# Pair products of a recommendation tower: operands split for fp32r, or plain fp32 matmuls of 64 rows in the halves of the array

## The chip, the cores and the metric

The kernel runs on one core of a Trainium2 chip (trn2). The metric is the device time of one execution in microseconds (us); three executions of the kernel before took 796.64 us (median), between 795.74 and 796.87.

## The reference

Forty embedding tables are looked up for 1024 samples, 64 numbers each. For each of the 780 pairs of fields i < j a 64x64 matrix W of its own is applied to field i, and the result is multiplied with field j and summed. The 780 sums of each sample and 16 dense numbers go through three layers.

```python
e = jnp.stack([tbl_0[ids[:, 0]], ..., tbl_39[ids[:, 39]]], axis=1)   # 1024 x 40 x 64
viW = jnp.einsum('bpd,pde->bpe', e[:, i_idx, :], W)                  # 780 pairs, 64 x 64 each
z = jnp.einsum('bpe,bpe->bp', viW, e[:, j_idx, :])                   # 1024 x 780
h = jnp.concatenate([z, dense_ctx], axis=1)                          # 1024 x 796
h = jnp.maximum(h @ W_top1 + b_top1, 0.0)                            # 512
h = jnp.maximum(h @ W_top2 + b_top2, 0.0)                            # 256
y = h @ W_top3
```

## The kernel before

The batch is eight tiles of 128 samples. They are worked off in two passes of four tiles (`PASSES`), and a pass has 39 stages: stage m pairs field m with the fields 0 to m-1. In one stage:

- GpSimd gathers field m of each tile of the pass by an indirect DMA (L703), 320 in all.
- SyncE copies that field twice side by side into `twin` (L661), and TensorE transposes it (L866), so that the same 64 numbers stand in the rows 0 to 63 and 64 to 127. ScalarE copies the transposed tile, rounded to fp32r, into the high part of `xsplit` (L738). The low part, what the rounding left, is made by VectorE for the first eight stages (L783), and after that by TensorE, which subtracts the high part in the accumulator (`x_cut`, L875), and ScalarE (L743).
- The weights come twice, in both halves of the rows. ScalarE rounds all 128 rows (L731), and VectorE or GpSimd put the low part into the rows 0 to 63 (`split_low`, L637). So one fp32r matmul over 128 rows multiplies x with the low and the high part of the weights at once; two of them, one for either part of x, make up the product (L895). The split weights are stored to DRAM (L665) and fetched again for the second pass (L675).
- The columns of a stage are cut into units of up to 16 pair columns (1024 numbers, two banks of PSUM). A unit is computed by TensorE into one of three slots (`TURN_SLOTS`), and VectorE multiplies it with the other fields into `prod` (L797, L799), one of ten slots.
- The sum over 64 numbers of every pair is made in one of four ways, chosen per unit (`how`): by ScalarE, one pair at a time (L750); by GpSimd, which adds halves (L716), VectorE doing the rest (L815); by TensorE, which adds quarters with an identity into `fold` (L911), in two halves of an instruction group between which units may come, VectorE doing the rest (L815); or by VectorE alone (L815).

The three layers (`mlp`, L930 to L949) run for each half of the batch as soon as its sums are there; their tasks for the first half and a part of those for the second stand between the units of the last pass, and the others come at the end.

The order of all this on every engine is made before the program is built: `Plan.rehearse` steps through the kernel with a cost for each step, and each engine then runs its list in exactly that order. If a step takes longer on the chip than the plan believes, everything behind it on that engine waits.

Of the kernel before, what the change touches and what calls it, by code (L numbers as in the profile page):

```python
# [5 lines left out]
F32 = mybir.dt.float32  # L34
F32R = mybir.dt.float32r
# [8 lines left out]
PASSES = ((0, 4), (4, 8))  # L44
TURN_BANKS = 2
TURN_SLOTS = 3
PIECE_PAIRS = 20
RAW_SLOTS = 3
# [4 lines left out]
W_SEMAPHORES = 12  # L53
VECTOR_SPLITS = 8


SLOW_STAGES = (9, 3)
# [3 lines left out]
LOW_UNITS = 1  # L61
EAGER_PIECES = 20
DIRECT_SUMS = (4, 9)
# [4 lines left out]
TWO_HALVINGS = 2000  # L68


class Unit:


    def __init__(self, p, m, tile, tiles, i0, i1):
        self.p, self.m, self.tile, self.tiles, self.i0, self.i1 = p, m, tile, tiles, i0, i1
        self.pairs = tiles * (i1 - i0)
        self.how = "vector"
        self.halvings = 1
# [3 lines left out]

# [6 lines left out]
class Plan:  # L89

# [10 lines left out]
    def __init__(self, F, D, B, KT, N1, N2):  # L101
        self.F, self.D, self.NB = F, D, B // P // HALVES
        assert PASSES[-1][1] == B // P
        per_bank = BANK // D
        self.units, self.pieces, self.tasks = [], [], []
        self.first_half = sum(t1 <= self.NB for _, t1 in PASSES)
        self.stages = [(p, m) for p in range(len(PASSES)) for m in range(1, F)]
        self.of_stage = []
        for p, m in self.stages:
            first = len(self.units)  # L110
            if m <= per_bank + 1:
                cuts = [0, m] if m <= per_bank else [0, m // 2, m]
                for t in range(*PASSES[p], TURN_BANKS):
                    self.units += [Unit(p, m, t, TURN_BANKS, a, b) for a, b in zip(cuts, cuts[1:])]
            else:
                parts = -(-m // (TURN_BANKS * per_bank))
                cuts = [m * k // parts for k in range(parts + 1)]
                if cuts[1] in (per_bank, per_bank + 1):
                    cuts[1] = m - per_bank - 2
                for t in range(*PASSES[p]):  # L120
                    self.units += [Unit(p, m, t, 1, a, b) for a, b in zip(cuts, cuts[1:])]
            self.of_stage.append(range(first, len(self.units)))
        self.stage_of = [s for s, span in enumerate(self.of_stage) for _ in span]
        for m in range(1, F):
            self.pieces += [(m, a, min(a + PIECE_PAIRS, m)) for a in range(0, m, PIECE_PAIRS)]
        for p in range(HALVES):
            width = B // HALVES
            w, cut = width // 2, 0
            if p < HALVES - 1:
                self.tasks += [Task("zt", p, k, 0, width) for k in range(KT)]  # L130
            else:

                cut = (F - 2) * (F - 3) // 2 // P
# [9 lines left out]


        half, self.place = F - 1, {}
        low, at = half, half
        for m in range(1, F):
            if at + m > low + half or m > half // 2:
                low = half - low
                at = low  # L150
            self.place[m] = at
            at += m
        self.low_by, self.out_by = {}, {}
# [3 lines left out]

    def x_on_vector(self, s):

        return s < VECTOR_SPLITS  # L160

    def w_at(self, m):

        return self.place[m]

    def overwritten(self, s):

        m = self.stages[s][1]
        mine, found = set(range(self.w_at(m), self.w_at(m) + m)), []
        for k in range(s - 1, -1, -1):  # L170
            n = self.stages[k][1]
            theirs = mine & set(range(self.w_at(n), self.w_at(n) + n))
            if theirs:
                found.append(k)
                mine -= theirs
            if not mine:
                break
        return found

    def pieces_of(self, m):  # L180
        return [q for q, piece in enumerate(self.pieces) if piece[0] == m]

    def zt_needs(self, task):
# [3 lines left out]
                if task.c0 // P <= unit.tile - first < -(-task.c1 // P) and unit.m * (unit.m - 1) // 2 < (task.n + 1) * P]  # L187
# [4 lines left out]
    def reader(self, turn):  # L192

        kind, n = turn
        return {"unit": ("product", n), "transpose": ("x_low", n), "mlp": ("mlp_out", n)}[kind]

    def rehearse(self):
        F, D, NB = self.F, self.D, self.NB
        units, pieces, stages, tasks = self.units, self.pieces, self.stages, self.tasks
# [5 lines left out]
        todo = {k: 0 for k in ("load", "w_high", "x_high", "transpose", "unit", "product", "x_low",  # L205
                               "x_cut", "twin", "store", "fetch", "mlp")}
        todo["fetch"] = F - 1
        gathers = [(p, f, t) for p in range(len(PASSES)) for f in (1, 0, *range(2, F)) for t in range(*PASSES[p])]
        sums = {"scalar": [], "tensor": [], "gpsimd": []}
        finishes, lows, outs = [], [], []  # L210
# [17 lines left out]
        def turn_free():  # L228
            return len(self.turns) < TURN_SLOTS or have(self.reader(self.turns[-TURN_SLOTS]))

        def lag(u):

# [5 lines left out]
        def dma(issue, *durations):  # L238

            for k, duration in enumerate(durations):  # L240
                dma_free[0] = max(dma_free[0], now + (k + 1) * issue + 650) + duration
            return issue * len(durations), dma_free[0] + 930 - now

        def sync():
            s = todo["twin"]
            if s < len(stages) and have(("gather", *stages[s])) and (s < X_SLOTS or have(("transpose", s - X_SLOTS))):
                return ("twin", s), *dma(650, *[182 * self.tiles_of(stages[s][0])] * 2)
            q = todo["load"]
            if q < len(pieces) and (q < RAW_SLOTS or have(("w_low", q - RAW_SLOTS))):
                return ("load", q), *dma(475, max(360, 1.42 * (pieces[q][2] - pieces[q][1]) * D))  # L250
            m = todo["store"] + 1
            if m < F and all(have(("w_low", q)) for q in self.pieces_of(m)):
                return ("store", m), *dma(475, 1.42 * m * D)
            s = todo["fetch"]
            if s < len(stages) and units_done(max(self.overwritten(s))) and have(("store", stages[s][1])) \
                    and have(*[("store", k + 1) for k in self.overwritten(s) if k < F - 1]):
                return ("fetch", s), *dma(475, 1.42 * stages[s][1] * D)
            if late_loads and units_done(self.first_half * (F - 1) + 9, "product"):
# [3 lines left out]
        def halving(u):  # L262
            return (2.34 - 2.34 / 2 ** units[u].halvings) * cols(u) + 30 * units[u].halvings

        def gpsimd():
            if gathers:
                p, f, _ = gathers[0]

                if p == 0 or stage_now() >= p * (F - 1) + f - GATHER_AHEAD:
                    return ("gather", *gathers[0]), 1040, 2800  # L270
            ready = [u for u in sums["gpsimd"] if have(("product", u))]
            if ready and (lag(ready[0]) > LAG["gpsimd"] or not lows):
                u = ready[0]
                return ("sum", u, 0), halving(u), None
            for q in lows:
                if have(("w_high", q)):
                    return ("w_low", q), 2.36 * (pieces[q][2] - pieces[q][1]) * D + 20, None
            if ready:
# [712 lines left out]
```

## Time and profile before

The profiled execution has a span of 791.8 us, 4.8 less than the median of 796.64; what lies around the span is not in the trace.

| engine | busy us | share of the span |
|---|---|---|
| TensorE, matmul (PE) | 681.1 | 86% |
| TensorE, weight load (PEld) | 549.7 | 69% |
| VectorE (DVE) | 641.0 | 81% |
| ScalarE (ACT) | 633.2 | 80% |
| GpSimd (POOL) | 649.6 | 82% |

The mean granted clock of TensorE is 0.974 of full speed. Busy time of PE holds the time that a matmul needs to run out of the array, so it is more than what its columns need. Idle time of 0.3 us stands between gathers and isn't in POOL's busy time.

### The profile page before, as it was taken

To read this page: it belongs to the slowest core of one execution; us is meant where nothing else is said; L and a number is where in the kernel's file an instruction comes from. 1 tells how busy PE (TensorE), PEld (TensorE's weight loads), DVE (VectorE), ACT (ScalarE), POOL (GpSimd) and SP (SyncE) were. 2 spreads that over 40 slices of the span, in tenths; PEclk is the share of its full clock that TensorE was granted. 3 is DMA by queue.
4 is the path that set the end of the run, shared out by engine and by line. 5 is a ranking of instruction groups with operands and counts; after the bars stand their busy time and mean duration, and the time that the engine had idled before them with its cause. 6 is when DMAs were issued, how large, how long until landed. Compare 5 with 4: busy or idle time off the path is not lost.

```text
span 791.8 us, 14382 instructions
## 1 busy us (share of the span) xinstructions
PE 681.1 (86%) x3454; PEld 549.7 (69%) x3454; DVE 641.0 (81%) x913; ACT 633.2 (80%) x4259; POOL 649.6 (82%) x646
## 2 busy tenths in 40 slices
PE   1467999998299999999997678898998999878997
PEld 1446888997188888989986466676776677655654
DVE  2464999998189999989989869887898999989930
ACT  3167999989189999999984769898997989889742
POOL 6777777777799999999987898888999999986720
PEclk9988999999699999999999979999999999999999
DMA  7656675656167767666255752344343434322000
GB/s 216 189 126 165 181 178 143 193 143 195 36 187 215 222 185 225 186 199 228 101 157 134 195 165 74 107 118 123 101 136 109 136 96 154 96 88 103 0 1 1
DMA packets 116287, 111.02 MB, mean 140 GB/s; under 512 B 92751, under 2 KB 96463, under 8 KB 114156
## 3 DMA queue, kind: packets, MB, share of 16 engines
q1 hardware_dynamic: 105964, 99.60, 43.0%
q0 software_dynamic: 10240, 10.51, 5.4%
q8 instruction: 29, 0.48, 0.2%
q14 instruction: 54, 0.44, 0.2%
HBM read 64.06 MB, written 25.56 MB: 113 GB/s over the span
## 4 chain that ended last, share of the span: by engine, by line
POOL 72%; issue 13%; PE 11%; DVE 3%; ACT 0%; DMA 0%; DVEq 0%; POOLq 0%
POOL emb L703 39%; POOL prod L716 27%; POOL wsplit L637 6%; PE uacc L895 5%; PE uacc L939 3%; DVE prod L797 2%; PE fold L911 1%; PE uacc L944 1%; DVE z L815 1%; PE uacc L935 1%; DMA idx<-in_ids 0%; PE uacc L949 0%; PE uacc L866 0%; ACT emb L768 0%; ACT emb L766 0%
## 5 line engine op out<-in xcount | busy, mean ns | idle before, releaser
L895 PE MATMUL uacc<-wsplit,xsplit 128*128 128x512 f32 (+7 forms) x2048 | 457.1, 365 | 52.7 <-DVE prod L797 19.4
L750 ACT ACTIVATE prod<-prod 128x64 f32<-128x64 f32 x2002 | 480.1, 245 | 23.7 <-DVE prod L797 20.5
L797 DVE TENSOR_TENSOR prod<-uacc,emb 128x768 f32<-128x768 f32 (+9 forms) x480 | 442.6, 965 | 21.6 <-PE uacc L895 17.8
L895 PEld LDWEIGHTS uacc<-wsplit,xsplit 128*128 128x128 f32 x2048 | 338.3, 194 | 129.4 <-DVE prod L797 37.8
L703 POOL DMA_INDIRECT emb<-in_tbl,idx x320 | 312.2, 976 | 85.5 <-issue 76.7
L750 ACT ACTIVATION_READ_ACCUMULATOR prod<-prod 128x1 f32 x2002 | 382.2, 191 | 0.0
L716 POOL TENSOR_TENSOR prod<-prod 128x416 f32<-128x416 f32 (+13 forms) x293 | 270.5, 937 | 21.3 <-DVE prod L797 13.7
L815 DVE TENSOR_REDUCE z<-prod 128x12 f32<-128x384 f32 (+18 forms) x269 | 142.1, 546 | 50.1 <-POOL prod L716 49.2
L911 PE MATMUL fold<-prod,ident 128*128 128x192 f32 (+9 forms) x688 | 138.2, 334 | 0.2 <-DVE prod L797 0.2
L911 PEld LDWEIGHTS fold<-prod,ident 128*128 128x128 f32 x688 | 113.3, 195 | 7.6 <-DVE prod L797 0.5
L738 ACT ACTIVATE xsplit<-uacc 128x512 fp32r<-128x512 f32 x78 | 45.8, 588 | 64.2 <-PE uacc L866 63.5
L866 PE MATMUL uacc<-ident,twin 128*128 128x128 f32 x312 | 52.2, 294 | 40.0 <-DMA twin<-emb 32.2
L866 PEld LDWEIGHTS uacc<-ident,twin 128*128 128x128 f32 x312 | 37.9, 149 | 52.9 <-issue 28.5
L637 POOL TENSOR_TENSOR wsplit<-raw,wsplit 64x1280 fp32r<-64x1280 f32 (+15 forms) x29 | 68.7, 2374 | 0.2
L731 ACT ACTIVATE wsplit<-raw 128x1280 fp32r<-128x1280 f32 (+19 forms) x58 | 52.9, 917 | 15.9 <-DMA raw<-in_weights 10.4
L743 ACT ACTIVATE xsplit<-uacc 128x512 fp32r<-128x512 f32 x70 | 41.1, 587 | 21.3 <-PE uacc L875 20.8
L939 PE MATMUL uacc<-emb 128*128 128x256 f32 (+2 forms) x184 | 55.1, 438 | 0.2
L939 PEld LDWEIGHTS uacc<-emb 128*128 128x128 f32 (+1 forms) x184 | 32.8, 189 | 17.9 <-issue 13.4
L799 DVE TENSOR_TENSOR prod<-uacc,emb 128x512 f32<-128x512 f32 (+7 forms) x40 | 29.0, 751 | 13.1 <-PE uacc L895 11.6
L637 DVE TENSOR_TENSOR wsplit<-raw,wsplit 64x1280 fp32r<-64x1280 f32 (+19 forms) x29 | 25.4, 884 | 16.7 <-ACT wsplit L731 16.7
L875 PE MATMUL uacc<-xsplit,minus_ident 128*128 128x512 f32 x70 | 32.3, 462 | 2.6 <-ACT xsplit L738 2.2
L815 DVE TENSOR_REDUCE z<-fold 128x11 f32<-128x176 f32 (+8 forms) x86 | 29.3, 346 | 3.7 <-PE fold L911 3.3
(22 smaller groups left out, 99.8 us busy)
## 6 DMA issues: line engine op xcount, KB each, us to landing
twin<-emb SPq DMA_DIRECT2D x156, 128.0 KB
raw<-in_weights SPq DMA_DIRECT2D x20, 640.0 KB, 4.6
emb<-in_tbl,idx POOLq DMA_INDIRECT x320, 2.7
emb<-in_w SPq DMA_DIRECT2D x1, 1536.0 KB
split_weights<-wsplit SPq DMA_DIRECT2D x1, 1248.0 KB, 5.1
wsplit<-split_weights SPq DMA_DIRECT2D x1, 1248.0 KB, 5.3
raw<-in_weights SPq DMA_DIRECT2D x2, 608.0 KB
split_weights<-wsplit SPq DMA_DIRECT2D x1, 1216.0 KB, 4.3
```

The lines of the kernel that those rows point to most:

```text
L637: eng.tensor_tensor(w, raw[0:D, q % RAW_SLOTS, 0:(b - a) * D], w.bitcast(F32), ALU.subtract).then_inc(w_low_by[plan.low_by[q]], 1)
L703: pool.indirect_dma_start(emb[:, t, m * D:(m + 1) * D], None, tables[m][:, :], bass.IndirectOffsetOnAxis(ap=idx[:, t, m:m + 1], axis=0)).t ...
L716: pool.tensor_tensor(v[:, :, 0:w], v[:, :, 0:w], v[:, :, w:2 * w], ALU.add).then_inc(halved, 1)
L731: act.activation(wsplit[:, w_of(m, a, b)], raw[:, n % RAW_SLOTS, 0:(b - a) * D], ACT.Copy).then_inc(w_high_done, 1)
L738: act.activation(xsplit[:, n % X_SLOTS, 0, 0:rows], acc("transpose", n)[:, 0, 0:rows], ACT.Copy).then_inc(x_high_done, 1)
L750: last = act.activation(pv[:, j * D:(j + 1) * D], pv[:, j * D:(j + 1) * D], ACT.Copy, accum_out=zv[:, j // each, j % each:j % each + 1])
L797: dve.tensor_tensor(product_of(n), u_in, e[:, 0, :], ALU.mult).then_inc(prod_ready, 1)
L815: dve.tensor_reduce(z_of(unit), v, AX.X, ALU.add).then_inc(z_by_vector, 1)
L866: last = pe.matmul(acc(kind, n)[:, 0, t * P:(t + 1) * P], twin[:, n % X_SLOTS, t, :, :].rearrange("p k d -> p (k d)"), ident[:, :], start= ...
L895: last = pe.matmul(acc(kind, n)[:, t + c // BANK, 0:w], xsplit[:, s % X_SLOTS, part, b0:b0 + P], wsplit[:, w0 + c:w0 + c + w], start=(part ...
L911: last = pe.matmul(dst, ident[:, :], v[:, :, o * FOLDED:(o + 1) * FOLDED], start=(o == 0), stop=(o == parts - 1))
L939: last = pe.matmul(dst, w1_sb[0:rows, k, task.n * P:(task.n + 1) * P], zt[0:rows, k, cols], start=(k == 0), stop=(k == task.k1 - 1))
```

## The change

The operands are no longer split. The fields are taken two at a time: a stage k has the fields 2k and 2k+1, so a pass has 20 stages. The two fields lie side by side in `emb` and are transposed together, field 2k into the rows 0 to 63 and 2k+1 into 64 to 127; one copy by ScalarE follows (`x_copy`), in fp32. The weights of the two fields stand in the two halves of the rows and are loaded in each pass as they are. A product is two plain fp32 matmuls of 64 rows for each tile, one for either field, into two different banks. The pair (2k, 2k+1) itself is a small unit of its own (`own`, one matmul of 64 columns for each tile, rows 64 to 127). There are three passes, of 2, 2 and 4 tiles.

Twins, the high and low parts, the cut, the store and the fetch of the weights are gone. The plan's costs are different, and it chooses the way of each sum anew. The rest (products, sums, layers) stays as it is, but for shapes.

```diff
-PASSES = ((0, 4), (4, 8))
+PASSES = ((0, 2), (2, 4), (4, 8))
+W_SLOTS = 4
-MLP_FROM, MLP_PACE = 11, 0.8
+MLP_FROM, MLP_PACE = 8, 1.2
-SUM_HORIZON = ({"scalar": 8000, "tensor": 2000, "gpsimd": 3000},
-               {"scalar": 14000, "tensor": 2000, "gpsimd": 6000})
+SUM_HORIZON = ({"scalar": 9000, "tensor": 4000, "gpsimd": 4000}, {"scalar": 9000, "tensor": 4000, "gpsimd": 4000},
+               {"scalar": 14000, "tensor": 4000, "gpsimd": 6000})
+def blocks(F, D):
+    width = BANK // D
+    found = []
+    for k in range(F // 2):
+        cuts = [*range(0, 2 * k, width), 2 * k]
+        found.append([(a, b) for a, b in zip(cuts, cuts[1:])])
+    return found
...
+            for a, b in spans[k]:
+                step = min(t1 - t0, max(1, per_bank // (b - a)))
+                step = {3: 2}.get(step, step)
+                for t in range(t0, t1, step):
+                    self.units.append(Unit(p, k, t, step, a, b, col))
+                col += 2 * (b - a)
+            self.units.append(Unit(p, k, t0, t1 - t0, 2 * k, 2 * k + 1, col))
...
-                return ("gather", *gathers[0]), 1040, 2800
+                return ("gather", *gathers[0]), 1250, 3000
...
         def unit_cost(u):
             unit = units[u]
-            banks = unit.tiles * -(-(unit.i1 - unit.i0) * D // BANK)
-            return max(cols(u) * 0.842, banks * 108) * cold((unit.p, unit.m))
+            n = (unit.i1 - unit.i0) * D
+            return unit.tiles * max(1.75 * n, 220) + 60
...
+                    k = stages[n][1]
+                    width = (2 * k + 1) * D
+                    if n >= W_SLOTS:
+                        wait_units(sp, n - W_SLOTS)
+                    sp.dma_start(w_sb[:, n % W_SLOTS, 0:width], weights[:, k * k * D:k * k * D + width]
+                                 ).then_inc(w_loaded[n % W_SLOTS], 16)
...
+                    act.activation(xt[:, n % X_SLOTS, 0:rows], acc("transpose", n)[:, 0, 0:rows],
+                                   ACT.Copy).then_inc(x_copied, 1)
...
                     for t in range(tiles):
                         last = pe.matmul(acc(kind, n)[:, 0, t * P:(t + 1) * P],
-                                         twin[:, n % X_SLOTS, t, :, :].rearrange("p k d -> p (k d)"), ident[:, :],
+                                         emb[:, PASSES[p][0] + t, 2 * k * D:2 * (k + 1) * D], ident[:, :],
                                          start=(t == 0), stop=(t == tiles - 1), is_transpose=True)
...
                     for t in range(unit.tiles):
                         b0 = (unit.tile + t - PASSES[unit.p][0]) * P
-                        for part in range(2):
-                            for c in range(0, width, BANK):
-                                w = min(BANK, width - c)
-                                last = pe.matmul(acc(kind, n)[:, t + c // BANK, 0:w],
-                                                 xsplit[:, s % X_SLOTS, part, b0:b0 + P],
-                                                 wsplit[:, w0 + c:w0 + c + w],
-                                                 start=(part == 0), stop=(part == 1))
+                        for g in range(2):
+                            if unit.own and g == 0:
+                                continue
+                            rows = slice(g * D, (g + 1) * D)
+                            last = pe.matmul(acc(kind, n)[:, 0 if unit.own else g, t * w:(t + 1) * w],
+                                             xt[rows, s % X_SLOTS, b0:b0 + P],
+                                             w_sb[rows, s % W_SLOTS, unit.i0 * D:unit.i1 * D],
+                                             start=True, stop=True)
                     last.then_inc(u_ready, 1)
```

## Rows read from the trace of the kernel before

**Rows 1.** Chain that ended last, by engine and line, from the page.
```profile
POOL 72%; issue 13%; PE 11%; DVE 3%; ACT 0%; DMA 0%; DVEq 0%; POOLq 0%
POOL emb L703 39%; POOL prod L716 27%; POOL wsplit L637 6%; PE uacc L895 5%; PE uacc L939 3%; DVE prod L797 2%; PE fold L911 1%; PE uacc L944 1%; DVE z L815 1%; PE uacc L935 1%; DMA idx<-in_ids 0%; PE uacc L949 0%; PE uacc L866 0%; ACT emb L768 0%; ACT emb L766 0%
```

**Rows 2.** Stretches of the span: busy us of each engine (instructions), clock, DMA share, GB/s.
```profile
0.00:50.00 50.00, 19.91 (x83) 16.19 (x84) 20.90 (x38) 14.17 (x41) 35.69 (x41) 0.97 0.68 184
50.00:100.00 50.00, 39.67 (x211) 33.69 (x211) 33.85 (x43) 41.97 (x260) 38.11 (x40) 0.93 0.64 169
...
400.00:500.00 100.00, 79.79 (x421) 62.80 (x419) 83.10 (x124) 71.74 (x453) 86.10 (x94) 0.95 0.51 136
...
0.00:753.00 753.00, 647.46 (x3336) 530.74 (x3337) 635.64 (x904) 620.01 (x4204) 645.88 (x643) 0.97 0.51 147
753.00:792.00 39.00, 33.65 (x120) 18.93 (x118) 5.38 (x10) 13.17 (x57) 3.69 (x4) 1.00 0.00 1
```

**Rows 3.** Timeline of POOL and PE around 200 us: start, us, engine, line.
```profile
192.11 0.94 POOL L703 DMA_INDIRECT emb<-in_tbl,idx  x1 [0.30 <-issue]
193.36 0.94 POOL L703 DMA_INDIRECT emb<-in_tbl,idx  x1 [0.30 <-issue]
...
199.27 1.00 PE L895 MATMUL uacc<-wsplit,xsplit 128*128 128x512 f32 x4
215.51 1.62 PE L895 MATMUL uacc<-wsplit,xsplit 128*128 128x512 f32 x4 [15.24 <-POOL wsplit L637]
```

**Rows 4.** Groups of instructions by line: busy us, mean ns | idle before, releaser.
```profile
L797 DVE TENSOR_TENSOR prod<-uacc,emb 128x768 f32<-128x768 f32 (+9 forms) x480 | 442.6, 965 | 21.6 <-PE uacc L895 17.8
L738 ACT ACTIVATE xsplit<-uacc 128x512 fp32r<-128x512 f32 x78 | 45.8, 588 | 64.2 <-PE uacc L866 63.5
L637 POOL TENSOR_TENSOR wsplit<-raw,wsplit 64x1280 fp32r<-64x1280 f32 (+15 forms) x29 | 68.7, 2374 | 0.2
L731 ACT ACTIVATE wsplit<-raw 128x1280 fp32r<-128x1280 f32 (+19 forms) x58 | 52.9, 917 | 15.9 <-DMA raw<-in_weights 10.4
L743 ACT ACTIVATE xsplit<-uacc 128x512 fp32r<-128x512 f32 x70 | 41.1, 587 | 21.3 <-PE uacc L875 20.8
L637 DVE TENSOR_TENSOR wsplit<-raw,wsplit 64x1280 fp32r<-64x1280 f32 (+19 forms) x29 | 25.4, 884 | 16.7 <-ACT wsplit L731 16.7
L783 DVE TENSOR_TENSOR xsplit<-uacc,xsplit 128x512 fp32r<-128x512 f32 x8 | 5.5, 688 | 11.5 <-ACT xsplit L738 11.5
```

**Rows 5.** The same view for TensorE's groups and the sums.
```profile
L895 PE MATMUL uacc<-wsplit,xsplit 128*128 128x512 f32 (+7 forms) x2048 | 457.1, 365 | 52.7 <-DVE prod L797 19.4
L911 PE MATMUL fold<-prod,ident 128*128 128x192 f32 (+9 forms) x688 | 138.2, 334 | 0.2 <-DVE prod L797 0.2
L866 PE MATMUL uacc<-ident,twin 128*128 128x128 f32 x312 | 52.2, 294 | 40.0 <-DMA twin<-emb 32.2
```

**Rows 6.** Timeline of PE: runs of records of one line, for their rate.
```profile
432.30 0.60 PE L866 MATMUL uacc<-ident,twin 128*128 128x128 f32 x4
433.90 0.39 PE L875 MATMUL uacc<-xsplit,minus_ident 128*128 128x512 f32 x1
447.22 2.56 PE L895 MATMUL uacc<-wsplit,xsplit 128*128 128x512 f32 x12
550.15 3.42 PE L939 MATMUL uacc<-emb 128*128 128x256 f32 x14
753.55 8.85 PE L939 MATMUL uacc<-emb 128*128 128x512 f32 x20
784.27 3.69 PE L944 MATMUL uacc<-emb,raw 128*128 128x256 f32 x16 [0.66 <-ACT emb L766]
```

**Rows 7.** Timeline of TensorE's weight loads, where one matmul has 28 rows.
```profile
765.25 0.41 PEld L939 LDWEIGHTS uacc<-emb 128*128 128x128 f32 x2
765.99 0.29 PEld L939 LDWEIGHTS uacc<-emb 28*128 28x128 f32 x2 [0.33 <-issue]
766.61 0.30 PEld L935 LDWEIGHTS uacc<-emb,ident 128*128 128x128 f32 x2 [0.33 <-issue]
```

**Rows 8.** Timeline of PE in the first pass: units and what stands between them.
```profile
304.87 1.94 PE L895 MATMUL uacc<-wsplit,xsplit 128*128 128x512 f32 x8
306.65 1.05 PE L911 MATMUL fold<-prod,ident 128*128 128x256 f32 x4
307.53 0.60 PE L866 MATMUL uacc<-ident,twin 128*128 128x128 f32 x4
307.97 1.03 PE L911 MATMUL fold<-prod,ident 128*128 128x256 f32 x4
308.65 1.01 PE L895 MATMUL uacc<-wsplit,xsplit 128*128 128x512 f32 x4
```

More of the change, by code:

```diff
@@ L142, in __init__ @@
                 self.tasks += [Task("y", p, 0, c, c + w)]
[L145 to L153, printed above, removed]
+        self.out_by = {}
         self.turns, self.folds = [], []
@@ L186, in zt_needs, with freed_by @@
         return [u for u, unit in enumerate(self.units)
[L187 removed]
+                if unit.tile - first < -(-task.c1 // P) and unit.tile + unit.tiles - first > task.c0 // P
+                and unit.tile // self.NB == task.p and unit.col < (task.n + 1) * P]
     def tiles_of(self, p):
         return PASSES[p][1] - PASSES[p][0]
[L192 removed]
+    def freed_by(self, turn):
         kind, n = turn
[L195 removed]
+        return {"unit": ("product", n), "transpose": ("x_copy", n), "mlp": ("mlp_out", n)}[kind]
     def rehearse(self):
         F, D, NB = self.F, self.D, self.NB
[L199 removed]
+        units, stages, tasks = self.units, self.stages, self.tasks
         done = {}
@@ L204, in rehearse @@
         work = {"scalar": 0.0, "tensor": 0.0, "gpsimd": 0.0}
[L205 to L208, printed above, removed]
+        todo = {k: 0 for k in ("load", "x_copy", "transpose", "unit", "product", "mlp")}
+        gathers = [(p, f, t) for p in range(len(PASSES)) for f in range(F) for t in range(*PASSES[p])]
         sums = {"scalar": [], "tensor": [], "gpsimd": []}
-        finishes, lows, outs = [], [], []
+        finishes, outs = [], []
         open_fold = []
@@ L241, in dma @@
                 dma_free[0] = max(dma_free[0], now + (k + 1) * issue + 650) + duration
-            return issue * len(durations), dma_free[0] + 930 - now
+            return issue * len(durations), dma_free[0] + 1200 - now
         def sync():
[L245 to L258, printed above, removed]
+            s = todo["load"]
+            if s < len(stages) and units_done(s - W_SLOTS):
+                return ("load", s), *dma(475, max(400, 2.2 * (2 * stages[s][1] + 1) * D))
+            if late_loads and units_done(self.first_half * (F // 2) + 2, "product"):
                 return ("w1", 0), 4000, 8000
@@ L262, in halving @@
         def halving(u):
-            return (2.34 - 2.34 / 2 ** units[u].halvings) * cols(u) + 30 * units[u].halvings
+            return sum(2.16 * cols(u) / 2 ** k + 184 for k in range(1, units[u].halvings + 1))
         def gpsimd():
@@ L497, in build @@
     N1, N2 = H1 // P, H2 // P
-    assert WIDTH == BANK
+    assert WIDTH == BANK and 2 * D == P
     plan = Plan(F, D, B, KT, N1, N2)
-    units, pieces, of_stage, stages, tasks = plan.units, plan.pieces, plan.of_stage, plan.stages, plan.tasks
-    base = [m * (m - 1) // 2 for m in range(F + 1)]
+    units, of_stage, stages, tasks = plan.units, plan.of_stage, plan.stages, plan.tasks
+    HALF_STAGES = plan.first_half * (F // 2)
     with ExitStack() as ctx:
@@ L971 @@
         "dense": np.asarray(inputs["dense_ctx"]),
-        "weights": np.concatenate([W[order].transpose(2, 0, 1).reshape(D, pairs * D)] * 2, axis=0),
+        "weights": stacked.reshape(2 * D, (F // 2) ** 2 * D),
         "eye": np.eye(P, dtype=np.float32),
```

345 lines of the change are left out of this document (99 added, 246 removed).

## The prediction

> **What bounds the kernel now.** I read the chain first, then the stretches, then the groups. The chain that ended last lies on GpSimd for 72%: 39% gathers, 27% halving sums, 6% low parts of the weights [rows 1]. The gathers start 1.25 us apart [rows 3], so 320 of them take 400 us, of which their busy time shows less. With the sums and the low parts GpSimd has hardly a gap from 3 us to 753 us. VectorE is busy for 635.6 us of those 753, ScalarE for 620.0, TensorE for 647.5 [rows 2]. So four engines stand at 82% or more, and the plan spreads the sums over them: what one engine is relieved of, the others can be given.
>
> The idle time is in few places. In the first 100 us VectorE is busy for 55, since a stage needs four gathers (5 us) and the small stages have less work than that [rows 2]. At 199.3 us TensorE stops for 15.2 us: the low part of a weight piece, which GpSimd makes, stands behind gathers that take 1.25 us where the plan has 1.04 [rows 3]. From 400 to 500 us, where the second pass begins, TensorE is busy for 79.8 and VectorE for 83.1 of 100 us [rows 2]. The layers of the last 39 us (753 to 792) leave VectorE idle [rows 2].
>
> TensorE's busy time hides how full it is, so I count its records at the rate at which they follow one another. Twelve fp32r records of 512 columns take 2.56 us, 0.213 each. Twenty records of a plain fp32 matmul of 512 columns take 8.85, some 0.43 each, and an fp32 matmul is two records (ten matmuls, 20 records). One record alone has a tail of 0.39 - 0.21 = 0.18. Four transposes in 0.60 are 0.105 each without it, which I take as the least for a small record [rows 6]. Then the work before 753 us is: 798,720 columns of fp32r (two parts of 780 x 64 x 8), 333 us; 312 transposes, 33; 70 cuts, 15; 688 fold records, whose mean of about 190 columns makes 0.16 each, 110 (busy 138.2 with tails [rows 5]); the layers there some 45. Together 536 of 753 us. TensorE isn't the bound; it has some 215 us of room, 80 of them where it has nothing to do.
>
> **The change, what it takes away.** ScalarE loses L731 (52.9), L738 (45.8) and L743 (41.1), 139.8 us [rows 4], and gets 60 copies. Forty of them have 256 columns and twenty have 512. At 588 ns for 512 [rows 4] and, by an estimate of 0.83 ns for a column, 375 for 256, that is 27 us: 113 less. GpSimd loses 68.7. VectorE loses 25.4 and 5.5; its products have the same columns in 455 units (I counted the cuts: 320 of 1024 numbers, 40 of 768, 35 of mixed width, 60 of one pair) where there were 520. Their sum at the means before is 480 x 0.965 plus 40 smaller [rows 4], and 65 fixed parts fewer, at the 0.15 us that a product has above 1.04 ns a column, are worth 10 us. In all 113 + 69 + 31 + 10 = 223 us of work off three engines. The stall of 15.2 us goes too, as no weight waits for GpSimd. Twins, stores and fetches leave the queue; TensorE then waits for weight loads issued four stages ahead, whose bytes, 13.1 MB a pass, are less than half of what the queue moved before. I cost the loads at nothing: in the large stages the cover is more than 10 us of units for each load, and without it a load would cost some 5 us a stage.
>
> **The pass order.** The first pass needs 80 gathers, 100 us, where it was 160, 200 us, and a stage of two fields and two tiles has four of them, 5 us, for twice the pairs of fields. So the stretch in which gathers set the pace is shorter, an estimate of 12 us won at the start out of the 45 that VectorE idles there [rows 2]. A third pass adds one more beginning with small stages. The one before costs TensorE 20 us of idle time, VectorE 17 [rows 2], but partly because of its 39 short stages; I take 15 for each of two.
>
> **TensorE's new work.** This is where the trace has no row of the thing itself. A large unit was four fp32r records, 0.85 us. It becomes two fp32 matmuls of 512 columns, four records of 0.43. If the halves of the array work at the same time, that is 0.85 again; if one after the other, 1.71. All units at full overlap: 320 x 0.85 = 273, 40 of 384 columns x 0.64 = 26, 40 tiles of 256 columns x 0.43 = 17, 40 of 128 x 0.44 = 18, 160 own products of two small records at 0.22 = 35. That is 369 us. With 160 transposes x 0.105 = 17, folds 110 as before, layers 45, TensorE has 541 us, as it had 536.
>
> What comes on top are the breaks. Two things make one dear.
> First, the number of rows changes. Where the last matmul of a layer has 28 rows, its weights are loaded only 0.33 us after the load before has ended, and 0.33 pass again before the next load of 128 rows; the loads with 128 rows on both sides have no such gap [rows 7]. Three such starts, 765.25, 765.99 and 766.61, are 0.74 and 0.62 apart, against 0.43 for two records of 256 columns: 0.31 and 0.19 more. Over a period, of which 0.1 comes back by an earlier load, I take 0.2 for a change, with 0.15 from the group of 14 records that ends in one (3.42 us, where 16 without one take 3.69 [rows 6]) as the other end. The changed kernel changes rows twice whenever a transpose, a fold or a layer task stands between units.
> The Trainium skill, "TensorEngine Tiling (Array Packing)", section "Key Properties", says that changing the tiling mode drains the array; the rows of 28 agree, with 0.33 us before each load. It speaks against this change, for which only the matmuls of the same mode would be free.
> Second, the skew. Of a field's two records the second must follow the first, as they use the same rows. The second field's records are issued behind both. If records start in the order of issue, they start one record time late: a unit alone takes three record times, 1.28 us, and only where the next unit follows at once is the array full again. So each break costs another 0.43 (none, if order is free).
> A break thus costs 0.2 x 2 + 0.43 = 0.83 us, with 0.3 and 0.83 as ends.
> How many? 60 transposes, some 64 folds (the 1020 pairs folded now, at 16 a unit) in two halves, 128, and 30 layer tasks before the end: 218 pieces. Some stand side by side, as fold, transpose, fold do here [rows 8]. I take 185 breaks, 154 us, and 25 more places where a unit waits for its slot and only the skew is lost, 11 us.
>
> **The sum.** TensorE: 541 + 154 + 11 = 706 us. It can't be busy in some 30 us at the start [rows 2], and 15 at each of two pass beginnings: 766 us until the last unit. Add the 39 us of layers behind it and the 4.8 around the span: 810 us. The work taken off the other engines brings nothing then, as TensorE is late for them; VectorE would have 600 us of work in 766. With 160 to 218 breaks it is 789 to 838, and with the waits of an order that the plan believes faster, up to 850. The span of this case is thus about 805 for 791.8.
>
> **Rivals.**
> *Breaks are cheap (faster).* If a change of rows costs little between 64 and 128, as only 28 against 128 is shown, and order doesn't keep the halves apart, TensorE has 541 + at most 56 (185 x 0.3). Then the balance of the four engines decides: 223 us less work spread over four is 56, the stall 15, the start 12, less 15 for the further pass beginning: 796.6 - 68 = 729, to 785 where it is half spent. I take 745. For it speaks that the same 4-record unit is no longer than before; against it the 0.33 us gaps [rows 7].
> *One after the other, or half clock (much slower).* If the halves don't overlap, units of 512, 384 and 256 columns cost twice: 316 us more; skew is no loss then, so breaks are 74. TensorE has 541 + 316 + 74 = 931, the kernel 931 + 60 + 44 = 1035. That is the case in which the change doesn't do what it says. It decides from the point where a large unit takes more than about 1.2 us in a row of units. Half an overlap lies midway between 810 and 1035, at some 920. A clock that falls to the lower level for a part of the time has the same sign; it is 0.97 in the mean before 753 us [rows 2].
> The Trainium skill, "TensorE: Matmul & The Clock Gate", section "Part 3: Packing small matmuls", gives 3.07 times the speed for four tiles of 32 rows and says that matmuls start and end in program order. By its ratio, 1.5 for two tiles (an estimate), a large unit would take 1.11 us, 84 us more in all, and the kernel some 890; no row here shows it.
> *Nothing moves.* TensorE's breaks take what the others win, between 795 and 798.
>
> **Chances.** Breaks bind (785 to 850, likeliest 810): 0.53. Cheap breaks (725 to 785): 0.31. No overlap or half of it: 0.13. Others 0.03. A measurement tells 0.2% from no change, 1.6 us. The first case puts 0.04 of its chance within that and 0.04 below; so faster 0.35, same 0.05, slower 0.60. The range from 740 to 880 leaves out 0.2: the lower part of cheap breaks, and most of no overlap. The first case's own range is 785 to 850.
>
> **What would show it.** Right: TensorE's group of unit matmuls has 2080 records (I count 4 for each tile of a unit, 2 for an own one), four of a large unit in a row take 0.85 us and alone 1.28 plus tail; gaps of 0.3 at weight loads wherever 64 and 128 rows meet; the chain lies on TensorE; VectorE and ScalarE below 80%, waiting for it. Cheap breaks: no such gaps, the chain on GpSimd and VectorE. No overlap: 1.7 us for a large unit. The first 100 us should show VectorE busier than 55. The number of folds is the plan's to choose, and fewer of them would make the time shorter by 2 x (0.83 + 0.85) = 3.4 us for each, if another engine takes its sum.

## The result: 718.57 us, and the profile after

The changed kernel takes 718.57 us (median of four runs, 717.61 to 719.61) for 796.75 of the kernel before beside it: a ratio of 0.9024, interval 0.9011 to 0.9037. The forecast was 810, from 740 to 880, slower. The time lies below the range and on the other side of "no change".

The page of the changed kernel: its span, the busy time of each engine, the share of TensorE in 40 slices, and the chain that ended last.

```profile
span 715.8 us, 13065 instructions
PE 678.1 (95%) x3240; PEld 373.3 (52%) x3240; DVE 605.2 (85%) x772; ACT 557.2 (78%) x4333; POOL 511.0 (71%) x490
PE   2699999999999999999999999999999999989997
...
PE 83%; DVE 8%; issue 5%; POOL 1%; ACT 1%; DMA 1%; DVEq 0%
```

TensorE is busy almost without a gap (95% of the span, 299 us from 100 to 400 us), and the chain, which lay on GpSimd [rows 1], lies on TensorE for 83%. That much of the likeliest case came true: TensorE is the bound. But it is a cheaper bound than I had it. Its granted clock is 1.00 in the profiled execution, where it was 0.974 before, some 41 us of the span at the lower level (an estimate from that mean, 2 x 0.026 x 791.8). What that is worth was not tried.

Its groups by line, with those of the products and sums (busy us, mean ns | idle before, releaser), to be read beside [rows 4] and [rows 5]:

```profile
L565 ACT ACTIVATE prod<-prod 128x64 f32<-128x64 f32 x2112 | 505.6, 243 | 99.8 <-DVE prod L614 99.1
L614 DVE TENSOR_TENSOR prod<-uacc,emb 128x1024 f32<-128x1024 f32 (+3 forms) x455 | 465.8, 1065 | 65.0 <-PE uacc L698 57.0
L698 PE MATMUL uacc<-w_sb,xt 64*128 64x512 f32 (+4 forms) x2080 | 420.6, 515 | 14.2 <-DVE prod L614 9.8
L547 POOL TENSOR_TENSOR prod<-prod 128x512 f32<-128x512 f32 (+1 forms) x166 | 206.4, 1246 | 86.1 <-DVE prod L614 84.2
L714 PE MATMUL fold<-prod,ident 128*128 128x256 f32 (+2 forms) x664 | 167.9, 384 | 1.2 <-DVE prod L614 1.2
```

The 2080 records and 455 products are those counted. ScalarE and GpSimd now wait for products (99.1 and 84.2 us), and VectorE for units (57.0). Before, GpSimd waited for products for 13.7 us.

The stretches, as in [rows 2]: busy us of PE, PEld, DVE, ACT and POOL.

```profile
0.00:50.00 50.00, 28.21 (x135) 18.67 (x136) 17.04 (x28) 24.06 (x176) 35.35 (x41) 1.00 0.36 95
50.00:100.00 50.00, 49.88 (x239) 27.36 (x237) 45.29 (x58) 49.55 (x406) 37.83 (x40) 1.00 0.45 133
400.00:500.00 100.00, 98.26 (x476) 51.05 (x478) 94.32 (x118) 92.92 (x729) 83.63 (x81) 1.00 0.26 79
```

The first 100 us hold 62 us of VectorE for 55 before, and from 400 to 500 us there is no dip, 98.3 and 94.3 for 79.8 and 83.1.

And TensorE's timeline in a dense part, with its weight loads below:

```profile
304.06 2.85 PE L698 MATMUL uacc<-w_sb,xt 64*128 64x512 f32 x12
306.83 1.99 PE L714 MATMUL fold<-prod,ident 128*128 128x256 f32 x8
308.76 2.85 PE L698 MATMUL uacc<-w_sb,xt 64*128 64x512 f32 x12
```
```profile
304.06 0.30 PEld L698 LDWEIGHTS uacc<-w_sb,xt 64*128 64x128 f32 x4 [0.33 <-issue]
304.59 0.19 PEld L698 LDWEIGHTS uacc<-w_sb,xt 64*128 64x128 f32 x2 [0.23 <-issue]
305.02 0.19 PEld L698 LDWEIGHTS uacc<-w_sb,xt 64*128 64x128 f32 x2 [0.23 <-issue]
```

Three large units are twelve records. With the skew they would have taken seven record times and a tail, 7 x 0.43 + 0.28 = 3.3 us. They take 2.85, six record times (2.56) and 0.29. The weights are loaded in pairs, 0.43 apart: both halves step together. From one group of units to the next, 304.06 to 308.76, are 4.70 us; the twelve records need 2.56 and the eight of the fold 1.71. What is left, 0.43, is two changes between 64 and 128 rows, 0.2 each as forecast. So the break costs 0.43, not 0.83. The whole trace agrees: read as the delay of the first record behind a change and of the one after that, against the steps between records of equal rows, the median is 0.20 us in either direction (102 places from a unit to a fold of 256 columns, 108 from other work to a unit of 512).

### The profile page after: what moved, and what is told of

It is laid out like the page before. It is cut to its first block, busy times and chain, and to the rows that moved or that the text cites. A ratio compares the mean times of both kernels' runs of the same rounds, so it can differ in the third digit from the quotient of the medians.

```text
span 715.8 us, 13065 instructions
## 1 busy us (share of the span) xinstructions
PE 678.1 (95%) x3240; PEld 373.3 (52%) x3240; DVE 605.2 (85%) x772; ACT 557.2 (78%) x4333; POOL 511.0 (71%) x490
## 4 chain that ended last, share of the span: by engine, by line
PE 83%; DVE 8%; issue 5%; POOL 1%; ACT 1%; DMA 1%; DVEq 0%
PE uacc L698 48%; PE fold L714 21%; PE uacc L742 8%; DVE prod L614 5%; PE uacc L680 3%; DVE z L628 3%; POOL emb L536 1%; PE uacc L747 1%; ACT prod L565 1%; PE uacc L738 1%; PE uacc L733 0%; DMA idx<-in_ids 0%; DMA emb<-in_tbl,idx 0%; PE uacc L752 0%; ACT emb L581 0%
## 5 line engine op out<-in xcount | busy, mean ns | idle before, releaser
L565 ACT ACTIVATE prod<-prod 128x64 f32<-128x64 f32 x2112 | 505.6, 243 | 99.8 <-DVE prod L614 99.1
L614 DVE TENSOR_TENSOR prod<-uacc,emb 128x1024 f32<-128x1024 f32 (+3 forms) x455 | 465.8, 1065 | 65.0 <-PE uacc L698 57.0
L698 PE MATMUL uacc<-w_sb,xt 64*128 64x512 f32 (+4 forms) x2080 | 420.6, 515 | 14.2 <-DVE prod L614 9.8
L698 PEld LDWEIGHTS uacc<-w_sb,xt 64*128 64x128 f32 x2080 | 190.0, 188 | 192.0 <-issue 100.5
L547 POOL TENSOR_TENSOR prod<-prod 128x512 f32<-128x512 f32 (+1 forms) x166 | 206.4, 1246 | 86.1 <-DVE prod L614 84.2
L714 PE MATMUL fold<-prod,ident 128*128 128x256 f32 (+2 forms) x664 | 167.9, 384 | 1.2 <-DVE prod L614 1.2
L628 DVE TENSOR_REDUCE z<-prod 128x16 f32<-128x512 f32 (+4 forms) x234 | 135.7, 594 | 3.1 <-POOL prod L547 2.6
L557 ACT ACTIVATE xt<-uacc 128x256 f32<-128x256 f32 (+1 forms) x60 | 26.3, 441 | 29.3 <-PE uacc L680 29.1
L742 PEld LDWEIGHTS uacc<-emb 128*128 128x128 f32 (+1 forms) x184 | 32.4, 188 | 24.9 <-issue 13.7
L680 PE MATMUL uacc<-ident,emb 128*128 128x128 f32 x160 | 29.9, 291 | 16.2 <-DMA emb<-in_tbl,idx 15.6
L628 DVE TENSOR_REDUCE z<-fold 128x16 f32<-128x256 f32 (+2 forms) x83 | 33.4, 404 | 11.0 <-PE fold L714 10.2
```

Source lines behind the costliest of these rows:

```text
L547: pool.tensor_tensor(v[:, :, 0:w], v[:, :, 0:w], v[:, :, w:2 * w], ALU.add).then_inc(halved, 1)
L557: act.activation(xt[:, n % X_SLOTS, 0:rows], acc("transpose", n)[:, 0, 0:rows], ACT.Copy).then_inc(x_copied, 1)
L565: last = act.activation(pv[:, j * D:(j + 1) * D], pv[:, j * D:(j + 1) * D], ACT.Copy, accum_out=zv[:, j // unit.each, c:c + 1])
L614: dve.tensor_tensor(v, u_in, e, ALU.mult).then_inc(prod_ready, 1)
L628: dve.tensor_reduce(z_of(unit), v, AX.X, ALU.add).then_inc(z_by_vector, 1)
L680: last = pe.matmul(acc(kind, n)[:, 0, t * P:(t + 1) * P], emb[:, PASSES[p][0] + t, 2 * k * D:2 * (k + 1) * D], ident[:, :], start=(t == 0) ...
```

## The experiments

The theory after the result is this: each half of the array has its own records and starts them when its rows are free (no skew); a change of rows costs 0.2; TensorE is the bound, so its terms set the time. The rivals: the gain comes from the work taken off the other engines, from the passes, or from the plan.

### Both fields in the same half

```diff
-                            rows = slice(g * D, (g + 1) * D)
+                            rows = slice(D, 2 * D)
```

> The changed kernel, but both fields' matmuls of a unit use the rows 64 to 127 of the array and of both operands, so the products of field 2k are computed with the other field's numbers. Records, columns, banks and waits are the same. If the halves of the array working at the same time carry the result, a large unit goes from 0.86 us to 1.71 and the kernel from 719 to about 1030 (316 us more of TensorE, which is the bound). If the gain is that of the three other engines, which lost 223 us of work, and TensorE has room, it stays below 850.

Measured: 1022.23 us in one run. Twelve records, three large units, on its timeline:

```profile
438.74 5.41 PE L698 MATMUL uacc<-w_sb,xt 64*128 64x512 f32 x12
```

5.41 for 2.85: two halves at once are worth 1.9 times, and without them the kernel would be 226 us slower than before. The rival "one after the other" had 1035 for this.

### The order of the matmuls

Each matmul of over 256 columns was cut in two. In one kernel the halves take turns, in the other both cuts of a field come in a row. The line with `sort` stands in `halves_in_turn` only:

```diff
-                        for g in range(2):
+                        cuts = [0, w // 2, w] if w > 256 else [0, w]
+                        parts = [(g, a, b) for g in range(2) for a, b in zip(cuts, cuts[1:])]
+                        parts.sort(key=lambda part: part[1])
+                        for g, a, b in parts:
...
```

> The changed kernel with every matmul of over 256 columns cut in two, issued in the order first cut of field 2k, first cut of 2k+1, second cut of 2k, second cut of 2k+1. It is the control for the run beside it: eight records of some 0.21 us where there were four of 0.43. Each half of the array has its own records, so a large unit stays at 0.86 us: 715 to 730. If more weight loads cost time, above 740.

> The same cuts, issued in the order both cuts of field 2k, then both of 2k+1. Theory that each half runs its own queue and starts as soon as its rows are free, whatever the order of issue: the first records of both halves start within 10 ns of each other and the time is that of halves_in_turn within 3 us. The prediction's theory, that records start in the order of issue, gives a lag of one or more record times of 0.21 at each of 166 breaks: 35 to 100 us more.

Measured: 719.92 in turn, 727.55 in a row, 7.6 us more (ratios to before 0.9058, interval 0.9034 to 0.9082, and 0.9138, 0.9112 to 0.9165). In the second, the records that start in the 50 ns after a fold:

```profile
353.91 0.49 PE L700 MATMUL uacc<-w_sb,xt 64*128 64x256 f32 x2
```

Two records start together there, 14 ns apart. Records of one half follow one another by 0.21 us or more, so these two lie in different halves, though four records of the one field are issued ahead of the other's first. If records started in the order of issue, the second would have come 0.21 us later. So a half doesn't wait for records of the other that were issued earlier, and the prediction's skew falls. The 3 us I allowed for were too few. In the trace of the second kernel some runs of units go with the halves half a record (0.11 us) apart after a record that had only one half to fill; 7.6 us over 166 groups is 0.05 for each. Whether this offset is the cause was not tried.

The Trainium skill, "TensorE: Matmul & The Clock Gate", section "Part 3: Packing small matmuls", has matmuls start in program order, and 3.07 times for four tiles. The first doesn't hold here across the halves, as the two records at 353.91 show; by the second I had estimated 1.5 for two, and 1.9 was measured.

### Folds of 64 rows

```diff
-                        last = pe.matmul(dst, ident[:, :], v[:, :, o * FOLDED:(o + 1) * FOLDED],
+                        last = pe.matmul(dst, ident[0:D, :], v[0:D, :, o * FOLDED:(o + 1) * FOLDED],
```

> The changed kernel, but the fold matmuls take only the rows 0 to 63 of the products and of the identity, so the folded sums of the samples 64 to 127 of a tile are missing. Records and columns are the same; what goes is the change between 64 and 128 rows at folds, some 210 of 324. Theory: a change costs 0.2 us and TensorE is the bound: 42 us less, 677 to 690. Rival one, a change costs nothing that matters, or TensorE isn't the bound: 715 to 720. Rival two, a change costs 0.4 with the skew: over 60 us less, below 660.

Measured: 701.98 us, a ratio of 0.8814 (0.8783 to 0.8845) to before, 16.6 less than the changed kernel. From its page and from TensorE's timeline:

```profile
PE 646.1 (92%) x3240; PEld 386.2 (55%) x3240; DVE 601.1 (86%) x772; ACT 554.6 (79%) x4333; POOL 510.2 (73%) x490
...
300.64 0.69 PE L698 MATMUL uacc<-w_sb,xt 64*128 64x512 f32 x1
300.85 0.38 PE L714 MATMUL fold<-prod,ident 64*128 64x256 f32 x1
```

Between the records of different rows I count 196 changes for 356: transposes next to folds, which had none between them, now have one. TensorE's busy time falls by 32.0 us (678.1 to 646.1). Divided by 160 changes that is 0.20, but this is not a clean price. The folds now use one half of the array only, and units run beside them: at 300.64 a unit's record starts in the other half, ahead of the last record of a fold that was issued before it (in the fold's own half the unit starts behind it, at 301.06). Folds and units overlap in this way for some 41 us (counted from the starts of the records and the time of their columns), and in return the two halves of the units drift apart. So the run removes changes and adds an overlap, and it doesn't separate the two; the price of 0.20 rests on the changed kernel's own timeline above. The expectation of 677 to 690 was missed: fewer changes went than the 210 it counted on, and only 16.6 of the 32 us reach the end. TensorE is the bound, but the three others are near it, in an order that is fixed. The run shows once more, with other work, that the halves start on their own.

### The work put back

```diff
+        def extra_work(name, eng, slots):
...
+                    if f % 2 and t == PASSES[n][1] - 1:
+                        extra_work('pool', pool, range(7, 10))
...
+                    extra_work('act', act, range(7))
...
+                    if unit.own:
+                        extra_work('dve', dve, range(10, 12))
```

GpSimd's stands after the last gather of a stage, ScalarE's after each copy, VectorE's after the own product. The plan's costs of these steps are raised to match.

> The changed kernel with the work that the change took off three engines put back, as small operations on the identity whose results nobody reads, and with their cost in the plan: seven copies of 128 columns by ScalarE at each stage (some 110 us in all), three additions by GpSimd (some 70), two by VectorE (some 35). If TensorE is the bound and the relief brought nothing, 719 to 730. If the relief carried a gain of 223 / 4, up to 775.

Measured: 781.32 us, 62.7 more than the changed kernel (0.9823 to before, 0.9794 to 0.9852). The extra work is busy for 89.6 + 67.5 + 50.1 = 207 us. Yet TensorE, which got none of it, is busier too, and the group that grew is the folds:

```profile
L737 PE MATMUL fold<-prod,ident 128*128 128x256 f32 (+2 forms) x888 | 223.7, 387 | 0.9 <-DVE prod L635 0.6
```

888 fold records for 664: 28 folds more. The plan, with three engines fuller, gives more sums to TensorE, whose busy time goes from 678.1 to 735.1, 57 us for the 62.7. So the relief of the others does count, though they aren't the bound. That it counts through the choice of who sums fits these numbers, but was not tried by itself: no run has the extra work and the folds of the changed kernel. The prediction said that the relief brings nothing, and this is its second fault. It also held the folds at the amount before. They are 83 for 86, but larger ones, 1256 pair columns (the records' columns, by 16) for some 1020: 134 us for 110.

### Fold halves joined

```diff
+            if open_fold:
+                f = open_fold[0]
+                return ("sum", f, 1), cols(f) * 0.834 + 60, cols(f) * 0.834 + 200
```

> The changed kernel, but the plan puts the second half of a fold right behind the first, so that no unit stands between them. Fewer changes between 64 and 128 rows at 0.2 us each: the 166 groups of units become 130 or so, some 70 changes fewer, 14 us off TensorE, of which half comes through as it did with 64-row folds: 708 to 714. If VectorE then waits longer for units, since 1.7 us of fold stand in a block: 719 or more.

Measured: 732.88 us (0.9208, 0.9182 to 0.9234), 14 slower. There are 52 changes of rows fewer (304 for 356), 10 us, but ScalarE waits 125.1 us for products, where it was 99.1, and the plan made 87 folds for 83, some 7 us more of their columns. TensorE's busy time is 683.8 for 678.1. So a part of the 14 us is more folding; that the block of 1.7 us in front of the units is the rest was not separated from it.

### Two passes

```diff
-PASSES = ((0, 2), (2, 4), (4, 8))
+PASSES = ((0, 4), (4, 8))
```

`SUM_HORIZON` loses the entry of the pass that goes.

> The changed kernel with two passes of four tiles. Theory: TensorE's work is the same, but for fewer small stages; the first pass needs 160 gathers at 1.25 us, so the start is slower by some 10 to 15 us and one pass beginning less gives back 5 to 10: 720 to 735. Rival, the passes carry much of the gain of 78: 750 or more.

Measured: 739.73 us (0.9285, 0.9253 to 0.9318), 21 slower, just over the range of the theory. In the first 100 us VectorE is busy for 7.8 + 36.4 = 44 us instead of 62:

```profile
0.00:50.00 50.00, 20.80 (x94) 16.12 (x96) 7.84 (x12) 11.73 (x71) 35.35 (x42) 1.00 0.24 61
50.00:100.00 50.00, 43.92 (x223) 26.36 (x222) 36.39 (x43) 43.33 (x347) 37.81 (x41) 0.93 0.26 74
```

VectorE does 18 us less in these 100 us, where I had put 12 for the start, and the whole is 21 us slower. So the 15 that I charged for one more beginning don't show.

### The plan's cost of a gather, in both kernels

```diff
-                    return ("gather", *gathers[0]), 1040, 2800
+                    return ("gather", *gathers[0]), 1250, 3000
```

That is the edit in the kernel before; the changed kernel got the reverse.

> The kernel before, with nothing changed but the plan's cost of a gather, 1250 for 1040, as the changed kernel has it. If the stall of 15.2 us at 199 us is the plan's error and nothing comes in its place: 780 to 785. If the time is GpSimd's work, 98% full, whatever the order: 792 to 798.

> The changed kernel, with the plan's cost of a gather set back to 1040 for 1250, the one plan cost that I found to matter before. There no weights wait for GpSimd, so a late GpSimd holds up only sums and transposes: 720 to 735. If the gain of 25 us that the right cost brings before is a gain of the plan that this kernel has too, 740 or more.

| plan's gather cost | kernel before | changed kernel | difference |
|---|---|---|---|
| 1040 | 795.1 to 796.8 | 764.49 | 32 |
| 1250 | 771.91 | 718.57 | 53 |

In both kernels the effect was larger than the likelier expectation, and in the changed one the alternative of 740 or more came: the one number, 1.25 us as [rows 3] show it, is worth 25 us before (0.971, 0.967 to 0.975) and 46 after (764.49 is 0.9613 of before, 0.9574 to 0.9651).

In the kernel before, the stall of 15.2 us had a second price, which I overlooked: TensorE's granted clock is lower behind it.

```profile
216.00:225.00 9.00, 9.00 (x39) 8.27 (x38) 5.58 (x11) 4.86 (x32) 8.26 (x11) 0.69 0.69 204
```

The clock is 0.69 in the mean there, so a part of these 9 us is at the lower level, 1.2 GHz, and four records of 512 columns take 1.62 us at 215.51 where they take 1.00 at 199.27 [rows 3]. With 1250 the stall is gone, and the mean clock is 0.98 to 0.99 in the four runs, for 0.97.

In the changed kernel with 1040 no single long stall stands; the waits for products grow everywhere, as these rows show (who waited for whom: us in total, times, longest):

```profile
ACT prod L565 <- DVE prod L614: 168.5, 80, 8.4
PEld uacc L698 <- DVE prod L614: 131.6, 167, 5.5
DVE z L628 <- POOL prod L547: 45.4, 30, 5.0
```

They were 99.1, 75.4 and 2.6 us. The third shows where it starts: VectorE, whose order is fixed, waits for GpSimd's sums, which come later than the plan believes; TensorE and ScalarE then wait for VectorE.

### All costs, and a plan searched anew, in the kernel before

`before_all_costs` takes the changed kernel's costs for halvings, products, finishes, copies and folds too; `before_replanned` adds other horizons, of which the cut shows the main one (`GATHER_AHEAD`, `MLP_PACE` and the weight of TensorE's spare time change too).

```diff
-SUM_HORIZON = ({"scalar": 8000, "tensor": 2000, "gpsimd": 3000},
-               {"scalar": 14000, "tensor": 2000, "gpsimd": 6000})
+SUM_HORIZON = ({"scalar": 8000, "tensor": 2300, "gpsimd": 2167}, {"scalar": 15697, "tensor": 1700, "gpsimd": 6000})
```

> The kernel before, its work unchanged, with the plan's costs of the changed kernel for gathers, halvings, products, finishes, copies and folds, and measured ones for the low parts. It tells how much of the 78 us is the plan's fit and not the matmuls. If fit is most of it: 730 to 760. If the split work and the twins are the larger part: 765 to 780, no more than 6 below the 772 of the right gather cost alone.

> The kernel before, its matmuls and split work unchanged, with the costs of before_all_costs in the plan and other horizons, chosen by the same search as those of replanned: 106 folds for 86, GpSimd 2303 pair columns for 2765. If the change itself, fp32 halves without the split work, is worth what is left between two well fitting plans, this stays near 765, some 75 above the 690.6 of the changed kernel with such a plan. If most of the 78 us were the plan's fit, it comes to 735 or less.

Measured: 779.27 (0.9808, 0.9769 to 0.9847) and 777.61 (0.9763, 0.9735 to 0.979), both a little slower than the 771.91 with the gather cost alone; the second was expected near 765. So fitting the plan in these two ways brought no more of the gain, though a better plan of the kernel before isn't ruled out. The best that I have of it is 772.

### No folds

```diff
+            spare["tensor"] = 1e9
```

> The changed kernel with no sum given to TensorE: its 1256 pair columns are spread by the plan over ScalarE (2464 for 2112), GpSimd (3240 for 2588) and VectorE (536 for 284). TensorE loses 134 us of fold records and most of 210 changes of rows. If TensorE alone sets the time, 680 or less. If all four engines are near their limit and the folds only shift work between them, the others become the bound: 745 to 775, with VectorE and GpSimd the busiest.

Measured: 767.71 us (0.9666, 0.9628 to 0.9705), 49 slower than with folds.

```profile
PE 593.1 (78%) x2576; PEld 287.8 (38%) x2576; DVE 617.0 (81%) x750; ACT 635.7 (83%) x5036; POOL 559.5 (73%) x535
```

TensorE has 85 us less to do, and the kernel is still slower. But most of the 49 us is one stall (who waited for whom: us in total, times, longest):

```profile
DVE z L629 <- POOL prod L548: 38.9, 2, 35.1
```

From 377.7 to 412.8 us VectorE waits for a sum of GpSimd's, which stands behind gathers for the last pass in GpSimd's order, and TensorE waits with it for 34.8. The mean clock of this execution is 0.90, where the changed kernel has 1.00, and no run tells what that costs of the other 14 us. So the time lies in the expected range, but it doesn't show that the others bind without folds, and where the best number of folds lies stays open.

### A better plan for the changed kernel

```diff
-            return unit.tiles * max(1.75 * n, 220) + 60
+            return unit.tiles * max(1.68 * n, 220 if unit.own else 430) + turning(True)
...
+        def turning(halves):
+            steps = self.order["tensor"]
+            return 200 if steps and (steps[-1][0] == "unit") != halves else 0
...
-SUM_HORIZON = ({"scalar": 9000, "tensor": 4000, "gpsimd": 4000}, {"scalar": 9000, "tensor": 4000, "gpsimd": 4000},
-               {"scalar": 14000, "tensor": 4000, "gpsimd": 6000})
+SUM_HORIZON = ({"scalar": 10350, "tensor": 3000, "gpsimd": 3449}, {"scalar": 15210, "tensor": 4000, "gpsimd": 5200}, {"scalar": 17078, "tensor": 2492, "gpsimd": 5202})
```

`GATHER_AHEAD` goes from 4 to 2, `MLP_FROM` and `MLP_PACE` to 5 and 1.0, `TWO_HALVINGS` from 1500 to 500, and the costs of transposes, folds and layers get `turning` too.

> The changed kernel with the costs of TensorE in the plan as the runs show them (a large unit 0.86 us, 108 ns a transpose, 0.2 us for a change between 64 and 128 rows) and with other horizons for the three kinds of sums: 61 folds for 83, ScalarE 2460 pair columns for 2112. The work is the same. TensorE loses 22 folds at 1.7 us and 46 changes at 0.2, 46 us, of which half comes through: 695 to 705. If a plan that fits better is worth nothing by itself: 715 to 722.

Measured: 690.55 us, 0.8683 of before (0.8658 to 0.8709), 28 less than the changed kernel and the fastest of all. It is 81 us below the best of the kernel before (771.91).

```profile
PE 638.9 (93%) x3064; PEld 342.8 (50%) x3064; DVE 594.5 (87%) x750; ACT 631.5 (92%) x5029; POOL 511.2 (75%) x491
...
ACT 50%; PE 39%; issue 4%; DVE 4%; POOL 2%; DMA 1%; DVEq 0%
```

TensorE has 39 us less, ScalarE, which had waited for 99 us, has 74 more, and the chain is shared by both. Costs, horizons and the other constants changed together, so none has a number of its own.

## Why the prediction was wrong, point by point

- *What bounds the kernel before.* GpSimd's chain, the stall at 199 us and the dense TensorE hold. The wrong gather cost is dearer than the stall of 15 us: it costs 25.
- *TensorE becomes the bound.* Right: 83% of the chain, 95% busy.
- *Full overlap of the halves.* Right: 0.86 us a large unit in a row (two record steps of 0.43), and 1.9 times by `same_half`.
- *A change of rows costs 0.2.* Right, 0.20 by the changed kernel's own timeline. The breaks were forecast at 185; the trace has 166 groups of units.
- *The skew, "if records start in the order of issue", 0.43 at each of 185 breaks and 25 other places, 90 us.* This is the step that failed. It is zero: both halves start 6 or 7 ns apart in all 140 groups of units that begin with a matmul of either half (304.06 is one), and 14 ns apart even where four records of one half are issued first (`halves_in_a_row`). The halves don't start in the order of issue.
- *The relief brings nothing.* Wrong: with 207 us of work back the kernel takes 63 us more and TensorE has 28 folds more (`work_back`). The sum had no term for this; it kept the folds of before and came 24 us short of those of the changed kernel.
- *The passes.* Worth 21 us, forecast at 12 less 15.

The sum, term by term (measured: records of the trace at their column time, the changes at 0.2):

| term, us | forecast | measured |
|---|---|---|
| units | 369 | 360 |
| transposes, folds, layers before the last unit | 17 + 110 + 45 | 17 + 134 + 50 |
| changes of rows | 74 | 68 (339) |
| skew | 91 | 0 |
| not covered (measured: what is left to the last unit) | 60 | 53 |
| after the last unit, around the span | 39 + 4.8 | 34 + 2.8 |
| sum | 810 | 719 |

The skew is as much as the 91 us between the sums. The other terms miss too, but cancel: folds and layers have 29 more, and the units, the changes, the uncovered time and the end 29 less. (The 9 less of the units are the 40 pieces of 128 columns, which I had at 0.44 us and which take 0.22.) So the sum without the skew would have said 719, a gain; that it would have met the time to the microsecond is luck. The rival of cheap breaks had the sign and 745, for another reason: the breaks aren't cheap in themselves, 68 us, they only lack their second half.

How the 78 us divide depends on the order of the steps. With the right gather cost first, 25 are the cost, which the kernel before can have too, and 53 the change. With the change first, at the old cost, 32 are the change and 46 the cost. The two add to one another, and no single share is the change's own. The overlap gives no gain by itself: a large unit took 0.85 us before and takes as much now; it is what keeps the plain fp32 matmuls from costing 300 us more. The gain must come from the passes and from the split work off three engines, less what the changes of rows cost. The passes are worth 21 taken alone from the changed kernel, and the work off the engines up to 63 by `work_back`. What these are one by one in the kernel before, and what the changed horizons are worth, was not tried.

## What to carry to other kernels

Two matmuls of 64 rows in the two halves of the array ran at once at 1.9 times even as plain fp32, so a product with 64 rows needs no splitting to fill the array; the price is 0.2 us wherever 64 and 128 rows meet, so count those places. Where an order is fixed ahead, check its costs against the trace first: one wrong number cost 25 us in one kernel and 46 in the other. And relief of an engine that isn't the bound can count where a planner may move the bound's work onto it, as `work_back` suggests.

## What the runs showed of the hardware that I had not expected

- The halves of the array don't wait for each other's records: after a fold both start within 50 ns, though four records of one are issued first (353.91 us in `halves_in_a_row`), and a unit's record starts ahead of a fold record issued before it (300.64 us in `fold_64_rows`).
- Eight records of 256 columns a unit, with twice the weight loads, cost nothing against four of 512 (719.92 for 718.57).
- A 28-row matmul inside 128-row work was a good stand-in for the price of going between 64 and 128 rows: 0.19 to 0.31 read there, 0.20 read on the changed kernel's timeline.
- A stall has a second price: behind one of 15.2 us TensorE's granted clock was 0.69, and four records of 512 columns took 1.62 us for 1.00 (216 us in the kernel before).
